# The FFN loop of a ViT tower: small sums, softmax weights and residual moved to other engines, and the decoding spread between the one-hot operations

**Profiler page.** The page is one execution under the profiler, slowest core; times in us unless marked ns, Lnnn a source line. Parts: engine busy times, 40 slices in busy tenths (PEclk is TensorE's granted clock), DMA queues, the critical chain, the costliest instruction groups (busy, mean ns, idle before and its releaser), DMA issues. The chain is left out here.

```text
span 7421.0 us, 210763 instructions
## 1 busy us (share of the span) xinstructions
PE 6325.6 (85%) x81086; PEld 4855.7 (65%) x81086; DVE 6462.9 (87%) x23467; ACT 3445.1 (46%) x7573; POOL 2207.5 (30%) x3167
## 2 busy tenths in 40 slices
PE   8899999999999992677777777689898989898988
PEld 7676676667666661455555555477777777777777
DVE  2788888888888886899999999699999999999998
ACT  1577676767677771455555555222222222222222
POOL 0344444444444443344444444101010101101010
PEclk9999999999999996788888888799998999999998
DMA  6222222222222220000000000100000000000000
GB/s 221 68 62 62 68 59 67 56 72 56 68 58 65 60 63 1 5 5 5 4 4 5 4 4 5 36 11 9 11 9 11 9 11 9 11 9 11 9 11 7
DMA packets 294704, 245.51 MB, mean 33 GB/s; under 512 B 36150, under 2 KB 284249, under 8 KB 293372
## 3 DMA queue, kind: packets, MB, share of 16 engines
q1 hardware_dynamic: 293756, 232.82, 11.4%
HBM read 61.50 MB, written 13.04 MB: 10 GB/s over the span
## 5 line engine op out<-in xcount | busy, mean ns | idle before, releaser
L624 DVE TENSOR_REDUCE negmax<-S 99x4 f32<-99x788 f32 x1024 | 997.7, 974 | 282.1 <-PE S L376 274.9
L499 ACT ACTIVATE probs<-ST 99x792 f32<-99x792 f32 x1024 | 848.1, 828 | 484.5 <-PE ST L386 479.3
L1452 PE MATMUL f_IN<-f_zT,f_wd 128*128 128x256 f32 x3200 | 827.0, 406 | 0.0
L1464 PE MATMUL f_AA<-f_hotp,f_hot 64*128 64x32 bf16 x38400 | 550.0, 175 | 278.5 <-DVE f_act L1726 232.1
L1464 PEld LDWEIGHTS f_AA<-f_hotp,f_hot 64*128 64x128 bf16 x38400 | 513.2, 94 | 380.9 <-issue 363.9
L1477 PEld LDWEIGHTS f_OT<-f_wu,f_act 128*128 128x128 f32 x6400 | 731.7, 192 | 6.0 <-issue 0.9
L1477 PE MATMUL f_OT<-f_wu,f_act 128*128 128x128 f32 x6400 | 732.2, 275 | 0.8 <-issue 0.8
L1452 PEld LDWEIGHTS f_IN<-f_zT,f_wd 128*128 128x128 f32 x3200 | 596.1, 198 | 146.7 <-issue 50.6
L1529 ACT ACTIVATE f_act<-f_IN 128x512 f32<-128x512 f32 x800 | 477.9, 597 | 430.0 <-PE f_IN L1452 430.0
L938 PE MATMUL a_SC<-a_kT,a_qm 128*128 128x198 f32 (+1 forms) x1716 | 499.6, 456 | 198.3 <-ACT a_kT L1016 174.2
L376 PE MATMUL S<-ks,qs 96*99 96x198 bf16 x4096 | 539.8, 254 | 107.8 <-DVE negmax L624 96.1
(11 more groups left out here) (191 smaller groups left out, 13021.4 us busy)
## 6 DMA issues: line engine op xcount, KB each, us to landing
qs<-parts SPq DMA_DIRECT2D x768, 99.0 KB, 2.2
ks<-parts SPq DMA_DIRECT2D x768, 99.0 KB, 2.3
xbuf<-x_in SPq DMA_DIRECT2D x64, 588.0 KB, 4.7
f_hx<-tokens SPq DMA_DIRECT2D x50, 128.0 KB, 3.2
f_hr<-tokens SPq DMA_DIRECT2D x50, 128.0 KB, 3.2
out<-f_hr SPq DMA_DIRECT2D x50, 128.0 KB, 1.8
qs<-mrows SPq DMA_DIRECT2D x256, 9.3 KB
tokens<-h SPq DMA_DIRECT2D x64, 49.5 KB
```

The lines of the kernel that those rows point to most:

```text
L499: A.activation(probs[:, p].rearrange("p h k w -> p h (k w)"), ST[:, :, 0:2 * W], ACT.Exp, scale=float(HD) ** -0.5).then_inc(st_taken, 1)
L624: V.tensor_reduce(negmax[:, j, :, 2 * p:2 * p + 2].rearrange("p q h -> p h q"), S[:, :, 0:2 * W].rearrange("p h (q k) -> p h q k", q=2)[:, ...
L1452: mm = nc.tensor.matmul(IN[k % 2][:, m * STEP:m * STEP + STEP], wd[:, 2 * k + m, :], zT[:, par, :], start=True, stop=True)
L1464: mm = nc.tensor.matmul(AA[slot][c][:, t * NP:t * NP + NP], hot[64 * c:64 * c + 64, g % 2, tt // TL, :, tt % TL], hotp[64 * c:64 * c + 64, ...
```

**Old kernel.**

| what | us |
|---|---|
| time before, median of 3 runs (7421.54 to 7423.89) | 7421.98 |
| the profiled execution's own time | 7422.8 |
| its span | 7421.0 |
| VectorE busy over the span | 6462.9 (87%) |
| TensorE busy over the span | 6325.6 (85%) |
| ScalarE busy over the span | 3445.1 (46%) |
| GpSimd busy over the span | 2207.5 (30%) |

**Reference program.**

```python
h = tower(x)                       # 64 images, 4 layers
h = concatenate([cls_tok, h])      # 64 x 198 tokens of 128
h = h + attention(layernorm(h))
h = h + ffn(layernorm(h))          # the change is in this line

def ffn(x):                        # 8 heads, 64 keys a side, top 8
    q = (x @ Wq + bq).reshape(-1, 8, 128)
    s1 = einsum('bhc,hnc->bhn', q[..., :64], keys[:, 0])
    s2 = einsum('bhc,hnc->bhn', q[..., 64:], keys[:, 1])
    s1t, i1 = top_k(s1, 8)
    s2t, i2 = top_k(s2, 8)
    all_scores = (s1t[..., :, None] + s2t[..., None, :])   # 64 pairs a head
    all_idx = i1[..., :, None] * 64 + i2[..., None, :]
    scores, best = top_k(all_scores, 8)
    indices = take_along_axis(all_idx, best)               # of 4096 experts
    inner = einsum('bd,bhkd->bhk', x, w_down[indices])
    vals = relu(inner) * softmax(scores)
    return einsum('bhk,bhkd->bd', vals, w_up[indices])
```

**Change tried.** The mean and variance for the layernorm are made by ScalarE (two passes with an accumulated output) and GpSimd. Softmax sum, reciprocal and product move to GpSimd. ScalarE copies the projected output from its bank and GpSimd adds the residual. The two halves of a `weigh` become one instruction over a tile of two banks. The steps of the decoding, which stood one behind another, are put between the parts of the one-hot groups (`hot_cols`, `hot_parts`, `hot_rows`). TensorE turns the next step's columns (`turn_cols`) ahead of units 6 and 7 of a step, the next step's units 0 and 1 stand ahead of the first half of `project`, and the second half stands behind unit 3 of the following step. Order of the streams and new functions, cut:

```diff
-        AA = [[bank(f"f_AA{s}{c}") for c in range(2)] for s in range(2)]
+        AA = [ctx.enter_context(nc.psum_tensor(f"f_AA{s}", [128, 2, 512], F32)) for s in range(2)]
...
+            turn_cols(0, 1)
+            turn_z(2)
+            weights(0, 0)
+            scores(2, 0, 0)
+            weights(0, 1)
             for n, pair, par, has1, has2, behind in steps(pe):
+                weights(n, 2)
+                if has2:
+                    scores(n + 2, par, 1)
+                weights(n, 3)
                 if behind:
-                    project(n - 1, 1 - par, 0)
-                turn_cols(n, n + 1 if has1 else n)
-                if behind:
-                    inner(n, par, range(INNER[-2], INNER[-1]))
                     project(n - 1, 1 - par, 1)
-                for u in range(UNITS):
-                    weights(n, u)
-                    if has2:
-                        if u == 1:
-                            turn_z(n + 2)
-                        elif 2 <= u < 6:
-                            scores(n + 2, par, u - 2)
-                    if has1 and u >= 2:
-                        inner(n + 1, 1 - par, range(INNER[u - 2], INNER[u - 1]))
-            project(NS - 1, (NS - 1) % 2, 0)
+                weights(n, 4)
+                if has2:
+                    scores(n + 2, par, 2)
+                weights(n, 5)
+                if has2:
+                    scores(n + 2, par, 3)
+                if has1:
+                    inner(n + 1, 1 - par, range(0, 7))
+                    turn_cols(n + 1, n + 2 if has2 else n + 1)
+                weights(n, 6)
+                if has1:
+                    inner(n + 1, 1 - par, range(7, 9))
+                weights(n, 7)
+                if has1:
+                    inner(n + 1, 1 - par, range(9, 16))
+                if n + 3 < NS:
+                    turn_z(n + 3)
+                if has1:
+                    weights(n + 1, 0)
+                if n + 3 < NS:
+                    scores(n + 3, 1 - par, 0)
+                if has1:
+                    weights(n + 1, 1)
+                project(n, par, 0)
             project(NS - 1, (NS - 1) % 2, 1)
...
+            def add_rows(fr, par):
+                if fr:
+                    upto(act, nmean_done, fr - 1, 1)
+                for c in range(2):
+                    last = nc.scalar.activation(junk[:, c], hx[:, par, c, :], ACT.Identity, accum_out=sums[:, c:c + 1])
+                last.then_inc(sums_done.sem, 1)
+
+            def add_squares(fr, par):
+                upto(act, nmean_done, fr, 1)
+                if fr:
+                    upto(act, veps_done, fr - 1, 1)
+                act.sem_inc(spare, 1)
+                for c in range(2):
+                    last = nc.scalar.activation(junk[:, 2 + c], hx[:, par, c, :], ACT.Square, bias=nmean[:, c:c + 1],
+                                                accum_out=squares[:, c:c + 1])
+                last.then_inc(squares_done.sem, 1)
+
+            def copy_out(n):
+                upto(act, out_ready, n, 1)
+                if n:
+                    upto(act, added, n - 1, 1)
+                nc.scalar.copy(res[:].rearrange("p c d -> p (c d)"), OT[:, 0:2 * DIM]).then_inc(out_taken.sem, 1)
...
-                copy_cols(n, par)
+                if has1:
+                    key_numbers(n + 1)
+                if n + 3 < NS:
+                    act.wait_ge(hx_loaded[1 - par], 16 * ((n + 3) // 2 + 1))
+                    add_rows(n + 3, 1 - par)
+                if has2:
+                    copy_scores(n + 2, par, 1)
+                if has1:
+                    exps(n + 1)
                 if behind:
-                    relu(n, par, range(INNER[-2], INNER[-1]))
+                    copy_out(n - 1)
                 if has2:
-                    act.wait_ge(hx_loaded[par], pair * 16 + 32)
-                    normalise(n + 2, par)
-                    copy_z(n + 2, par)
-                if has1 and behind:
-                    upto(act, out_ready, n - 1, 1)
-                    act.sem_inc(spare, 1)
-                for u in range(2, UNITS):
-                    if has2 and 2 <= u < 6:
-                        copy_scores(n + 2, par, u - 2)
-                    if has1:
-                        if u == 2:
-                            key_numbers(n + 1)
-                        if u == UNITS - 1:
-                            exps(n + 1)
-                        relu(n + 1, 1 - par, range(INNER[u - 2], INNER[u - 1]))
+                    copy_scores(n + 2, par, 2)
+                    copy_scores(n + 2, par, 3)
+                if n + 3 < NS:
+                    add_squares(n + 3, 1 - par)
+                if has1:
+                    relu(n + 1, 1 - par, range(0, 7))
+                    copy_cols(n + 1, 1 - par)
+                    relu(n + 1, 1 - par, range(7, 11))
+                if n + 3 < NS:
+                    normalise(n + 3, 1 - par)
+                if has1:
+                    relu(n + 1, 1 - par, range(11, 16))
+                if n + 3 < NS:
+                    copy_z(n + 3, 1 - par)
+                    copy_scores(n + 3, 1 - par, 0)
+            copy_out(NS - 1)
...
-            def statistics(fr, par):
-                upto(dve, mv_done, fr, 0)
-                for c in range(2):
-                    V.bn_stats(stats[:, c, :], hx[:, par, c, :]).then_inc(stats_done.sem, 1)
-                upto(dve, stats_done, fr, 2)
-                upto(dve, shift_done, fr, 0)
-                dve.sem_inc(spare, 1)
-                for c in range(2):
-                    agg = V.bn_aggr(mv[:, c, :], stats[:, c, :])
-                agg.then_inc(mv_done.sem, 1)
...
-                V.tensor_reduce(esum[:, 0, :], ex[:, 1], axis=AX.X, op=ALU.add).then_inc(dve_step.sem, 1)
...
-                V.reciprocal(esum[:, 1, :], esum[:, 0, :]).then_inc(dve_step.sem, 1)
...
-                V.tensor_tensor(wcol[:].rearrange("p (c k h) -> p c h k", c=2, k=TK),
-                                ex[:, 1].rearrange("p (c h) k -> p c h k", c=2),
-                                esum[:, 1, :].rearrange("p (c h o) -> p c h o", c=2, o=1).to_broadcast([TP, 2, HEADS, TK]),
-                                ALU.mult).then_inc(weights_done.sem, 1)
...
-            def weigh(n, par, u, some=(0, 1)):
+            def weigh(n, par, u):
                 slot, t0 = u % 2, u * UNIT
                 if u == 0:
                     upto(dve, inner_taken, n, NP // 2)
                 upto(dve, aa_ready[slot], n, u // 2 + 1)
-                for c in some:
-                    sl = act_in[:, par, :, c * TP + t0:c * TP + t0 + UNIT]
-                    last = V.tensor_tensor(sl, sl, AA[slot][c][:].rearrange("p (t n) -> p n t", n=NP), ALU.mult)
-                if c == 1:
-                    last.then_inc(aa_taken[slot].sem, 1)
-                elif u == UNITS - 1:
-                    last.then_inc(half_weighed.sem, 1)
-
-            def add_back(n, par):
-                upto(dve, out_ready, n, 1)
-                hp = hr[:, par].rearrange("p c d -> p (c d)")
-                V.tensor_tensor(hp, hp, OT[:, 0:2 * DIM], ALU.add).then_inc(added.sem, 1)
-
-            dve.wait_ge(filled, 5)
+                sl = act_in[:, par].rearrange("p n (c t) -> p n c t", c=2)[:, :, :, t0:t0 + UNIT]
+                last = V.tensor_tensor(sl, sl, AA[slot][:].rearrange("p c (t n) -> p n c t", n=NP), ALU.mult)
+                last.then_inc(aa_taken[slot].sem, 1)
...
             for n, pair, par, has1, has2, behind in steps(dve):
-                fr, other = n + 1, 1 - par
-                if has2:
-                    dve.wait_ge(hx_loaded[par], pair * 16 + 32)
-                    statistics(n + 2, par)
-                if has1:
-                    best_keys(fr, other)
-                hot_group(n, par, 0)
-                if has1:
-                    key_numbers(fr, other)
-                hot_group(n, par, 1)
-                if behind:
-                    dve.wait_ge(hr_loaded[other], pair * 16 + 16 * par)
-                    add_back(n - 1, other)
+                hot_cols(n, par, 1)
+                hot_parts(n, par, 1)
+                hot_rows(n, par, 1)
                 weigh(n, par, 0)
                 weigh(n, par, 1)
-                hot_group(n, par, 2)
+                if has1:
+                    best_pairs(n + 1)
+                    pair_numbers(n + 1)
+                hot_cols(n, par, 2)
+                if has1:
+                    first_ranks(n + 1)
+                hot_parts(n, par, 2)
+                if has1:
+                    second_ranks(n + 1)
+                hot_rows(n, par, 2)
+                if has1:
+                    compare_ranks(n + 1)
                 weigh(n, par, 2)
+                if has1:
+                    numbers_at_ranks(n + 1)
                 weigh(n, par, 3)
                 if has1:
-                    best_pairs(fr)
-                hot_group(n, par, 3)
+                    add_fours(n + 1)
```

(200 more changed lines are left out.)

73 lines of the change are left out of this document (44 added, 29 removed).

**Predicted.** VectorE's stream was taken to set the FFN step, TensorE close behind; 2.7 us less work plus fewer waits cut 53.53 to 49.3 us, 210 us over fifty steps, giving 7212 us, between 7150 and 7300.

**After the run.** Run time went down by 3.2%.

The kernel after takes 7185.15 us (median of 4 runs, 7183.34 to 7187.62), the kernel before 7422.93 us in the runs beside it: ratio 0.9681, 95% interval 0.9668 to 0.9694, so 237.8 us less. The profiled execution has a span of 7181.5 us.

The account below looks back on a forecast made before the run.

Parts of the forecast that it names:

- VectorE's stream sets the step before, with TensorE close behind: In the FFN, VectorE, busy 50.6 us of a 53.53 us step, sets its length; TensorE is busy 48.5 us.
- statistics, softmax sums and residual give 2.2 us a step: In each FFN step, moving these three off VectorE takes away 0.88, 0.91 and 0.41 us of its work.
- the merged multiplications save some 0.5 us: In each FFN step, eight merged multiplications save VectorE some 0.5 us of fixed cost, an estimate.
- decoding between the one-hot operations hides waits, and early columns remove the waits of 0.75 and 1.2 us: In each FFN step, VectorE's dependent-operation waits are hidden; most of 0.75 us for columns and 1.2 us for units goes.
- not all stalls go, since both engines want about 48 us: In the new order some FFN stalls remain, so a step takes 49.3 us rather than 48 us.
- TensorE needs 47 to 48.5 us: In the new order, TensorE takes this per FFN step, waiting twice for one to three microseconds at most.
- the way to end slower: Handover stalls or slowed one-hot operations in FFN: 4.2 us a step cancels the gain, 6 us gives 7510; chance 0.08.
- 2.7 us of busy time go, in fifty steps of 4.2 us less: VectorE loses 2.7 us busy time a step, leaving 48 us; fifty FFN steps of 4.2 us less save 210 us.

**Why the prediction was right in size and wrong in its reason.**

The main cause of the 237.8 us is the order of the work, not the work taken from VectorE. With the order changed alone, all of the old work on VectorE and the multiplications in halves, the kernel took 7263 us, 157 us less than before. With the work moved alone and the old order kept it took 7434 us beside 7427 us of before, nothing gained.

The forecast was 7212 us, a step of 49.3 instead of 53.5 us. The measured time is 7185 us, inside the forecast range. Point by point:

- **That VectorE's stream sets the step before, with TensorE close behind.** This step failed. VectorE was busy 50.23 of 53.48 us a step, but taking 1.20 us from it in the old order left the step at 53.54 us: its idle time grew from 3.24 to 4.51 us, mostly before the first one-hot operation, which needs the turned columns. The step was set by a loop: turned columns, two one-hot groups and the key numbers on VectorE (16.6 us to the first multiplication), units 2 to 7 and the first half of the projection on TensorE (some 36 us), then the next columns. A high busy share on both engines looked like two streams of equal length, and was one chain that went through both in turn.
- **That statistics, softmax sums and residual give 2.2 us a step.** The mechanism holds only in the new order, and the size was off: with that work put back into the kernel after, the time rose by 56 us, 0.99 us of busy time and 0.29 us of idle time a step. The sum was made of mean durations, and VectorE's instructions overlap their neighbours: from the new order with this work on VectorE to the kernel after, the durations add up to 2.15 us a step less, but 1.15 us less of them overlaps. In the old order, their removal cut the busy time by 1.20 us. Some of it also came back through GpSimd: the comparison of ranks took 1226 ns before, 1218 ns in the new order with the old work, and 1395 ns on average with the softmax on GpSimd.
- **That the merged multiplications save some 0.5 us.** Near. With the halves apart again the kernel after took 7229 us, 44 us more, of which 0.56 us a step are busy time; with the new order and without the moved work, merging them brought 22 us (7263 to 7241 us). The Trainium skill, "Perfetto Trace Analysis", section "Optimizing Scalar/DVE Operations", puts the fixed cost of a VectorE instruction at about 60 ns on SBUF and 125 ns on PSUM and advises larger operations where the engine is saturated; the measured 0.07 us for each of the eight instructions, which have one input in PSUM and one in SBUF, lies near the figure for SBUF.
- **That decoding between the one-hot operations hides waits, and early columns remove the waits of 0.75 and 1.2 us.** Right, and more than forecast. VectorE's idle time fell by 2.97 us a step. The order alone also cut its busy time by 0.91 us, which the prediction had no term for. A third of that is overlap of neighbours that don't depend on each other (0.07 to 0.08 us for each pair in the kernel after); the other two thirds are shorter durations of the same operations, the last two of the decoding (392 and 388 to 278 ns) and the 32 searches of the top keys (210 to 204 ns) among them, and why they are shorter stays open. With the decoding in one piece again the kernel after took 106 us more, and with the columns turned behind units 6 and 7 171 us more. (These two overlap and don't add up with the rest.)
- **That not all stalls go, since both engines want about 48 us.** Too careful. VectorE is left with 0.27 us of idle time a step, and TensorE waits 1.0 us.
- **That TensorE needs 47 to 48.5 us.** It needs 46.76 us, 1.47 us less than before, without less work: before, it stood some 4.5 us for VectorE in each step and then worked at half clock for some us. The last section shows it.
- **That GpSimd's added work could slow VectorE's one-hot operations, or longer handovers stall a stream (the way to end slower).** Neither cost much. The large one-hot comparison took 2292 instead of 2284 ns on average; what got slower is the comparison of ranks (1226 to 1395 ns) and the first sum of the decoding (683 to 855 ns), 0.34 us a step together. No wait of VectorE or TensorE from 5000 to 7000 us is for GpSimd.
- **That 2.7 us of busy time go, in fifty steps of 4.2 us less.** That the sum came near is in part luck. VectorE's busy time fell by 2.55 us a step, but by other parts: 0.91 us by the order, forecast at nothing, 0.65 us by the merge and 0.99 us by the moved work instead of 2.2 us. The step lost 5.5 us instead of 4.2 us, because nearly all idle time went, and the start and the end of the FFN took 17 us of the kernel back.

In sums of the kernel: the order 157 us, the merge on top of it 22 us, the moved work on top of both 56 us, 235 us of 238. Each of these runs had its own runs of the kernel before beside it, and these differ by 6 us, so the parts are good to some 6 us. In another sequence the parts would share the gain otherwise: the moved work came to nothing when it was the first.

What stayed open: the loop has several places where the new order opens it (columns earlier, the first one-hot group and units 0 and 1 of the next step ahead of the projection, its second half later). Only the place of the columns and that of the decoding were moved back one at a time.

**What to carry to other kernels.**

Where two engines are both busy about 90%, look at which one waits at which point in a step before taking work off either: if each waits for the other in every step, as here, suspect a loop through both. Here less work beside the loop only lengthened a wait (7434 against 7427 us). Reorder first, by making the hand-over early (here the columns, 171 us by their place alone), and put operations that depend on each other apart; then the remaining busy time is worth cutting. Size a removal by start-to-start times or by the engine's busy share, not by a sum of durations that overlap.

**What the hardware showed that was not expected.**

**The stand of TensorE in each step was paid twice.** The windows of TensorE in a step of the kernel before; the columns are window, length, busy time, granted clock, then the DMA:

```profile
6050.00:6058.00 8.00, 3.27 (x194) 0.73 0.05 14
6058.00:6064.00 6.00, 5.93 (x104) 0.51 0.21 55
6064.00:6090.00 26.00, 26.00 (x574) 1.00 0.01 3
```

And in a step of the kernel after, around its wait:

```profile
6332.00:6340.00 8.00, 7.45 (x74) 1.00 0.01 2
6340.00:6342.00 2.00, 1.37 (x97) 1.00 0.00 0
6342.00:6350.00 8.00, 7.99 (x119) 1.00 0.19 53
```

Before, TensorE stood for most of the time from 6052.5 to 6058 us, and the matmuls of the next 6 us ran at a granted clock of 0.51, the lower of its levels (1.2 GHz), before it rose to 1.00 (2.4 GHz). After, the wait of about 1.2 us here (6340 us) leaves the clock at 1.00. That is the rule but not always so. In another step of the kernel after, TensorE waited 1.38 us up to 6051.55 us, and its clock then fell:

```profile
6050.00:6052.00 2.00, 0.62 (x39) 1.00 0.00 0
6054.00:6056.00 2.00, 2.00 (x81) 0.50 0.51 135
```

From 5000 to 7000 us TensorE stood 26 times for more than 0.8 us in the kernel after, at most 1.60 us. Behind two of these (1.27 and 1.38 us) the clock fell to 0.50 for some us; behind the others, longer ones among them, it stayed. What sets them apart, no run shows. Over 2000 us the clock is 0.92 and 1.00, which goes with the 1.47 us of TensorE's busy time that a step lost.

**GpSimd's added work stretches VectorE's operations beside it.** The view of the tile of the rank comparison, in the kernel before, with the old work in the new order, and after:

```profile
L1649 DVE TENSOR_TENSOR f_same<-f_rankf,f_places x38: 1224/1226/1227, 5011.3 to 6989.8; 128x2048 bf16<-128x2048 bf16 x38
```

```profile
L1679 DVE TENSOR_TENSOR f_same<-f_rankf,f_places x40: 1214/1218/1225, 5041.4 to 6963.1; 128x2048 bf16<-128x2048 bf16 x40
```

```profile
L1706 DVE TENSOR_TENSOR f_same<-f_rankf,f_places x41: 1210/1446/1453, 5041.7 to 6960.0; 128x2048 bf16<-128x2048 bf16 x41
```

The median rises by 0.22 us where the softmax weights are made on GpSimd, and not in every step. It goes by what GpSimd does meanwhile: in the 5 of the 41 steps in which no conversion to bf16 ran on GpSimd beside the comparison it took 1210 to 1230 ns, in the other 36 it took 1303 to 1453 ns. In the old order with the work moved its mean is 1418 ns as well. GpSimd pays more: the first conversion of the weights to bf16 (128x128) took 290 ns on average before, 1142 ns after, and 2057 ns in the new order with the old work, where most of it lies beside the large one-hot comparison. The Trainium skill, "SBUF — State Buffer", section "SBUF: two separate sides", says that VectorE and GpSimd share a pair of ports, and that of a VectorE operation with two inputs in SBUF and a GpSimd operation that reads SBUF the one that starts first has the pair for its whole instruction while the other is blocked. The trace, in which this comparison has two such inputs, agrees in that both engines stretch side by side; it does not show the lock itself.

**A power on GpSimd is dear.** The reciprocal of the softmax sums as a power took 3229 ns on average, 2938 ns in the median, for 128x16 elements (L1895 below, kernel after), where VectorE's reciprocal of the same size took 245 ns. Spans on GpSimd are rough, but it starts nothing else meanwhile. It is off the path here: neither TensorE nor VectorE waits for GpSimd.

```profile
L1895 POOL TENSOR_TENSOR f_esum<-f_esum,f_negone 128x16 f32<-128x16 f32 x41 | 132.4, 3229 | 3.2
```
